# SyncE's row addresses read from a table in DRAM instead of SBUF

**Trace summary.** One profiled execution on the slowest core, in us unless ns is written; L12 is line 12 of the kernel. 1 busy time (PEld: TensorE's weight loads), 2 busy tenths in 40 slices (PEclk: granted clock), 3 DMA queues, 4 the chain that ended last, 5 costly groups with the idle time before them and its releaser, 6 DMA issues. The chain is left out here.

```text
span 4239.8 us, 41979 instructions
## 1 busy us (share of the span) xinstructions
PE 2281.3 (54%) x6940; PEld 1204.4 (28%) x6940; DVE 2702.6 (64%) x4189; ACT 1723.3 (41%) x1957; POOL 3145.5 (74%) x3324
## 2 busy tenths in 40 slices
PE   4777777777777777666533333333333333333345
PEld 2434434444444434333521111111111111111123
DVE  6545554545544544445447778777887778877896
ACT  2222222222222222222125556555665556655572
POOL 5777777777777777777777777777777777777775
PEclk8656565665656666666556666665666666665656
DMA  5454454454454454454124544445444445444452
GB/s 180 154 175 156 148 182 154 148 171 165 148 174 163 148 177 160 149 167 141 42 85 141 169 169 162 160 147 169 169 159 158 152 169 169 159 155 154 161 179 84
DMA packets 194922, 654.37 MB, mean 154 GB/s; under 512 B 72994, under 2 KB 78169, under 8 KB 180188
## 3 DMA queue, kind: packets, MB, share of 16 engines
q10 hardware_dynamic: 69641, 476.37, 30.0%
q0 software_dynamic: 106080, 162.38, 15.6%
q1 hardware_dynamic: 18931, 12.95, 1.0%
HBM read 379.26 MB, written 272.16 MB: 154 GB/s over the span
## 5 line engine op out<-in xcount | busy, mean ns | idle before, releaser
L405 POOL DMA_INDIRECT h_src<-h_tab,sources x1582 | 1499.7, 948 | 507.1 <-issue 475.5
L956 POOL DMA_INDIRECT fetched<-tab,sources x1575 | 1486.2, 944 | 488.7 <-issue 480.0
L1246 PE MATMUL zb_ps<-fetched,ident 128*128 128x496 f32 (+7 forms) x440 | 408.7, 1020 | 1010.6 <-DMA fetched<-tab,sources 987.1
L439 PE MATMUL hw<-w_twice,soft 128*128 128x128 f32 x1612 | 529.1, 428 | 529.8 <-DVE msg L630 525.8
L606 DVE TENSOR_SCALAR zc<-z,b1h 128x512 f32<-128x512 f32 x248 | 161.3, 650 | 880.8 <-PE z L424 879.6
L439 PEld LDWEIGHTS hw<-w_twice,soft 128*128 128x128 f32 x1612 | 384.6, 295 | 904.1 <-issue 873.7
L509 ACT ACTIVATE lg<-zc 128x512 f32<-128x512 f32 x248 | 136.4, 550 | 1197.9 <-DVE zc L606 1066.4
L1114 DVE TENSOR_TENSOR_SCAN units<-mask,zb_ps 128x512 f32<-128x512 f32 (+7 forms) x220 | 255.5, 1162 | 390.4 <-PE zb_ps L1246 374.8
L441 PE MATMUL hw<-w_twice,edge 128*128 128x128 f32 x1612 | 473.0, 393 | 0.0
L1239 PE MATMUL zb_ps<-units,ident 128*128 128x496 f32 (+7 forms) x440 | 312.5, 803 | 244.2 <-DVE pw_ps L1118 238.8
L998 ACT ACTIVATE wt<-wt 128x496 f32<-128x496 f32 (+7 forms) x220 | 131.0, 595 | 754.3 <-DVE wt L1117 749.5
(11 more groups left out here) (219 smaller groups left out, 3365.4 us busy)
## 6 DMA issues: line engine op xcount, KB each, us to landing
rbf<-in_rbf_t ACTq DMA_DIRECT2D x61, 1664.0 KB
s<-rows ACTq DMA_DIRECT2D x48, 1984.0 KB
h_src<-h_tab SPq DMA_DIRECT2D x3840, 0.2 KB
fetched<-tab SPq DMA_DIRECT2D x3712, 0.5 KB
edge<-in_ef_t ACTq DMA_DIRECT2D x61, 832.0 KB, 7.2
s<-rows ACTq DMA_DIRECT2D x61, 832.0 KB, 4.6
v<-zeros ACTq DMA_DIRECT2D x61, 832.0 KB
vin<-v ACTq DMA_DIRECT2D x48, 992.0 KB
```

Source lines behind the costliest of these rows:

```text
L405: nc.gpsimd.indirect_dma_start(g[k % 2][:, t, :], None, d.h1_tab, bass.IndirectOffsetOnAxis(m.sources[:, edge_at:edge_at + 1], 0)).then_in ...
L439: nc.tensor.matmul(out[:, at:at + P], soft[k % 2][:, col:col + P], m.w2_twice[:, :], start=(r == 0), stop=False, skip_group_check=True)
L956: nc.gpsimd.indirect_dma_start(g[k % G2][:, t, :], None, d.tab2, bass.IndirectOffsetOnAxis(m.sources[:, edge_at:edge_at + 1], 0)).then_inc ...
L1246: nc.tensor.matmul(out[:, :, 1:], m.ident[:, :], g[k % G2][:, 0:SIZES2[k], c].rearrange("p t c -> p c t"), start=False, stop=True, skip_gr ...
```

**Starting point.**

- median of 3 runs: 4243.2 us (4241.09 to 4243.44)
- profiled execution: 4241.78 us, span 4239.8 us
- GpSimd busy: 3145.5 us (74%)
- VectorE busy: 2702.6 us (64%)
- TensorE matmul busy: 2281.3 us (54%), mean granted clock 0.622
- DMA: 654.37 MB, mean 154 GB/s

**Task.**

```python
def L0(new_node, rbf, edge_f, src, dst, W1, b1, W2, b2, W3, b3):
    h = softplus_b05(rbf @ W1 + b1) @ W2 + b2
    m = new_node[src] * h + (edge_f @ W3 + b3)
    return segment_sum(m, dst, num_segments=N)

def L1(features, W_lin, b_lin, W_out, b_out, src, dst):
    ef = concatenate([features[src], features[dst]], axis=-1)
    att = relu(ef @ W_lin.T + b_lin)
    mx = segment_max(att, dst)
    ex = exp(att - mx[dst])
    alpha = ex / segment_sum(ex, dst)[dst]
    return segment_sum(alpha * ef, dst) @ W_out.T + b_out

h = maximum(layernorm(x), 0); x = x + L0(h, edge_attr_128, edge_attr_64, src, dst, ...)
h = maximum(layernorm(x), 0); x = x + L1(h, ..., src, dst)
```

**Patch.** SyncE first stores the two scaled address tables from SBUF to two new DRAM tensors, waits for both stores, and then loads its registers from these tensors, in both phases. What is loaded, how many at a time, and the row DMAs themselves stay as they are.

```diff
@@ message phase, SyncE
             sp.wait_ge(s.row_at_ready, 2)
+            sp.dma_start(d.row_at1, m.row_at1[:, :]).then_inc(s.row_at_stored, 16)
+            sp.dma_start(d.row_at2, m.row_at2[:, :]).then_inc(s.row_at_stored, 16)
+            sp.wait_ge(s.row_at_stored, 32)
             for i, k in enumerate(FETCHED1):
                 if k >= 2:
                     sp.wait_ge(s.msg_ready, GROUP_AT[k - 1])
-                fetch_rows(nc, sp, m.row_at1, i, d.h1_tab, g[k % 2][:, SIZES[k] - 1, :], s.fetched1_in[k % 2])
+                fetch_rows(nc, sp, d.row_at1, i, d.h1_tab, g[k % 2][:, SIZES[k] - 1, :], s.fetched1_in[k % 2])
@@ softmax phase, SyncE
             for i, k in enumerate(FETCHED2):
                 if k >= G2:
                     sp.wait_ge(s.q_ready, BLOCKS * (k - G2 + 1))
-                fetch_rows(nc, sp, m.row_at2, i, d.tab2, g[k % G2][:, K2 - 1, :], s.fetched2_in[k % G2])
+                fetch_rows(nc, sp, d.row_at2, i, d.tab2, g[k % G2][:, K2 - 1, :], s.fetched2_in[k % G2])
@@ DRAM tensors
+        self.row_at1 = nc.dram_tensor("row_at1_tab", [len(FETCHED1), P], i32).ap()
+        self.row_at2 = nc.dram_tensor("row_at2_tab", [len(FETCHED2), P], i32).ap()
```

More of the change, by code:

```diff
@@ L1406, in __init__ @@
         self.row_at_ready = sem("row_at_ready")
+        self.row_at_stored = sem("row_at_stored")
         self.fetched1_in = [sem(f"fetched1_in{q}") for q in range(2)]
```

**Predicted.** GpSimd's queue was taken to bound both edge phases, with SyncE becoming the bound after the change: 820 us of longer loads, less 260 us of waits and some 200 us of stalls, some 360 us later, 4600 us, range 4235 to 4980.

**Effect.** The kernel now needs 3.2% more time.

The changed kernel takes 4375.94 us, median of 4 runs (4372.79 to 4380.51), beside 4242.97 us of the kernel before in the same comparison: ratio 1.0315, 95% interval 1.0302 to 1.0328. It is 133 us slower.

The account below looks back on a forecast made before the run.

Parts of the forecast that it names:

- GpSimd is the bound before, so a faster SyncE gains nothing: Both edge phases: GpSimd's gathers run back to back, 1582 x 1.27 us and 1575 x 1.25 us; only a slower SyncE moves the end.
- The load is a chain of round trips, one per register, longer from DRAM: SyncE's load of 32 addresses: 2.32 us from SBUF, 73 ns each if register by register; DRAM round trips longer than SBUF's.
- Two and a half times 2.32 us adds 3.5 us a block, 820 us: SyncE's 236 address loads: an assumed DRAM price of two and a half times SBUF's adds 3.5 us a block, 820 us.
- Less 260 us of waits: SyncE's waits for free buffers, 129.5 and 131.1 us in the two phases, were to absorb 260 us of longer loads.
- Some 200 us of stalls that the pause lets drain: SyncE's blocks in which the queue itself stalls: the longer load lets these stalls drain, taking some 200 us off.
- Some microseconds before the first row: SyncE's start: two added stores and one wait cost some microseconds before the first row.

**Why the prediction had the direction right and the size wrong.**

The prediction was 4600 us, some 360 us more than before; the kernel took 4375.94 us, 133 us more. The main cause of the slowdown: SyncE's load of 32 row addresses takes 3.86 us from DRAM where it took 2.18 us from SBUF (medians), 961.1 us instead of 662.7 us over the kernel's 236 loads. SyncE had 260.6 us of waits for buffers to lose, could lose 206 of them, and then held up VectorE, TensorE and through them GpSimd. With the same loads from DRAM but only for every second block of 32 rows (the block behind reuses its addresses, so half of SyncE's rows are not the reference's), the kernel took 4242.14 us, the time of before; with two loads from SBUF for each block and no table in DRAM, it took 4617.23 us with the same few waits left. So it is time in the loads, not traffic. The stores and their wait alone cost nothing (4242.67 us); behind the longer loads the 17 us by which they delay SyncE count as well.

Point by point:

- **GpSimd is the bound before, so a faster SyncE gains nothing: right.** With the loads halved in number, SyncE's waits rose to 375.7 us and the time did not move.
- **The load is a chain of round trips, one per register, longer from DRAM: right in that the time grows with the registers.** Loads of 16 and of 32 took 2.01 and 3.86 us, 115 ns a register; that each register is a round trip of its own is not shown. From SBUF 2.18 us over 32 registers are at most 68 ns each. The Trainium skill says in "Runtime: NRT & Kernel Launch", section "Instruction fetch mechanics", that a TENSOR_LOAD, as the trace names these loads, costs about 200 ns a register, even in bulk. By that figure 32 of them would take an estimated 6.4 us; the trace shows 3.86 us and decides.
- **"Two and a half times 2.32 us adds 3.5 us a block, 820 us": this is the term that failed.** The factor of two and a half came from no measurement. The median load grew 1.77 times, from 2.18 by 1.68 us; and because the time of the loads above their median shrank, the mean grew only from 2.81 to 4.07 us, 1.26 us a block, 298 us.
- **"Less 260 us of waits": too much; 206 us were to be had.** In the softmax phase all 131 us went. In the message phase 54.7 us stayed, 29 times 1.9 us: SyncE's tiles there lie in odd chunks, all in one of the two buffers, so it always waits until its last tile has landed and been used before it fetches the next. With two loads from SBUF a block, 54.2 us stayed as well: this is the floor of that loop, not slack.
- **"Some 200 us of stalls that the pause lets drain": a third, and elsewhere.** The row issues themselves did not get shorter: without the first, whose 13.0 us fell to 0.3 as the stores stand at its place now, they took 2036.3 us in sum before and 2071.7 after, 35 us more. What shrank is the loads' excess over their median, from 662.7 - 236 x 2.177 = 149 us to 961.1 - 236 x 3.860 = 50 us. Those 99 us are already in the 298; net of the issues, some 63 us of stalls went.
- **"Some microseconds before the first row": 17 us, which the sum left out, and they count.** The first load started at 61.2 us instead of 31.6, 29.6 us later. The first store's issue took 15.0 us, but before the change the first row's issue took 13.0 us at that place and now takes 0.3, which gives 12.7 us of the delay back. With the first tile's addresses from SBUF and the wait for the stores behind it the kernel took 4356.8 us, 19 us less than the changed one; 13.7 us of it is the earlier first load, some 6 us the shorter loads of that tile.

With the measured terms the sum is 298 - 206 = 92 us, plus 17 for the start and 35.5 for the other row issues: 144.5 us, and with 6.5 us of SyncE's other instructions in the softmax phase 151 us. That is what the trace shows of SyncE alone: 110.8 us more to its last row of the message phase, and 40.5 us more from its first load to its last row of the softmax phase. The span grew by 134.8 us: GpSimd's gathers of the softmax phase began 103.8 us later, 7.0 less than SyncE's 110.8, and from there the end came 31.0 us later, 9.5 less than SyncE's 40.5, as SyncE's last row is not the last work of either phase. What made the row issues longer stays open. The 360 us of the prediction came from a price of the load that was nearly three times too high (820 for 298 us), only partly set off by waits and stalls that were credited at more than twice what the waits gave (460 for 206 us).

The phases bear unequal parts: with DRAM in the softmax phase alone the kernel took 4272.36 us, 30 us more than before, since SyncE's time for a tile there (1845.24 / 29 = 63.6 us, three tiles in 190.9) passes GpSimd's for the same five chunks (152 gathers x 1.248 = 189.7 us) by little; in the message phase it is 1996.72 / 30 = 66.6 us against 51 x 1.248 = 63.6 us for two chunks, and the start comes on top. A lag of SyncE also has to use up the buffers before GpSimd feels it. In the message phase SyncE's last row of a chunk came 24 us behind GpSimd's last gather of it at the first tile (8 us before the change) and some 59 us from the twelfth tile on; GpSimd's waits of over 0.4 us begin at 800 us. In the softmax phase the lag still grew at the end, to 40 us, and 20.0 of GpSimd's 20.9 us of waits lie behind 4100 us.

**What to carry to other kernels.**

A load of addresses into an engine's registers is paid by the register, and where the addresses lie sets the price: here 68 ns each from SBUF at most, 115 ns from DRAM. Look for the load's own record before estimating it from gaps. An engine that runs beside the bound and waits for 7% of its time has less slack than its waits say: take off the part that is its own round trip, here 54.7 of 260.6 us. A fixed cost at the start, which slack hides as long as there is some, comes back once the engine is the bound: here the pause cost nothing with loads from SBUF, and the kernel was 19 us shorter without it and with one tile's loads from SBUF when the others came from DRAM.

**What the runs showed of the hardware.**

- Loads from SBUF can be disturbed for long: median 2.18 us, longest 8.54 us; in the message phase the load ahead of a tile's last 32 rows took 5.56 us on average before, while that ahead of the first 32 took 2.08. From DRAM the same two are 4.80 and 3.61 us. The disturbance is smaller in absolute terms from DRAM, which hid a part of its higher price. A disturbance that misses the loads can fall on the row issues: with the stores alone, loads from SBUF took 24 us less in sum than before and the row issues behind the first 28 us more. What disturbs them was not tried.
- Smaller loads do not keep the sum: from DRAM, 472 loads of 16 addresses took 1071.9 us, 236 of 32 took 961.1 us, and the kernel was 124 us slower with the smaller ones.
